# fc2 with the weights stationary, its bias on ScalarE and the result turned back to tokens

## The chip, the core and the metric

The program runs on one core of a Trainium2 chip. A core has five engines that run side by side: TensorE (PE in the profile, with its weight loads as PEld), VectorE (DVE), ScalarE (ACT), GpSimd (POOL) and SyncE (SP), which here issues the transfers of rows. Matmuls write to PSUM, which TensorE cannot read and GpSimd does not touch here; what a matmul leaves there is read by VectorE or ScalarE. The metric is device time in microseconds (us). A matmul has a stationary operand, which is loaded first (a weight load), and a moving one, whose columns run through it.

## What is computed

One Swin block with shifted windows over x of 32 images of 56 x 56 tokens with 128 channels, all in float32:

```python
h = _layernorm(x, norm1_g, norm1_b)
h = roll by (-3, -3), cut into 7 x 7 windows (N = 49 tokens)
q, k, v = (hw @ qkv_w + qkv_b), 16 heads of 8
attn = softmax(q * SCALE @ k.T + relative bias + mask)
ow = (attn @ v) @ proj_w + proj_b, windows put back, roll by (3, 3)
x = shortcut + h
m = _layernorm(xt, norm2_g, norm2_b)
m = gelu(m @ fc1_w + fc1_b, approximate=False)     # 128 -> 512
m = m @ fc2_w + fc2_b                              # 512 -> 128
xt = xt + m
```

The change is about the last two lines.

## The kernel before

A *unit* is 7 rows of two images: 112 partitions (2 x 56 tokens of a row) by 7 rows by 128 channels. One pass of the loop has 4 units, and there are 32 passes, so 128 units. In one unit's slot the engines work on several units at a time: attention of unit j, projection and residual of unit j - 1 and the MLP of unit j - 2. The slot has four groups g = 0 to 3 of four windows each. Every engine has its own instruction stream, written out by hand in the same order of units and groups, and the streams meet at semaphores. Nothing reorders them.

In each group PE does `scores`, `turn_maxima` and `weigh_values` of attention, then `scores_for_max` of two groups ahead, whose row maxima DVE takes (`maxima`). Between these stand the other parts of the layer: fc1 in g = 0 (two chunks H0 and H1 before `scores_for_max`, H2 to H7 after it), the projection and Q and K in g = 1, V and the first half of fc2 (Fa) in g = 2, the turns to channels of xn1 (T1a, T1b) and xn2 (Ta, Tb) and the second half of fc2 (Fb) in g = 3. Halves are 4 and 3 of the 7 rows.

The results of these other parts share three PSUM banks, GB0 to GB2. `general_bank_plan` hands them out round robin in the written order of uses: the use at place i gets bank i modulo 3. A use waits (`wait_bank`) until the use before it in its bank has been read (`gb_free`); its reader waits until it is full (`gb_full`). So which engine must have read what, before PE may go on, follows from the order of the names in the list `unit`.

Before, fc2 makes tokens directly: `gT` (gelu of fc1, channels by tokens) is the stationary operand, in 28 pieces of 112 tokens, and `w2` the moving one with 128 columns. The bank then holds tokens by channels, and DVE adds it to X2 (`mlp_out`, L671), to which POOL has already added the bias of fc2 (`add_fc2_bias`, L417). The adds stand in g = 2 (Fa) and g = 3 (Fb), each behind the maxima of its group. SP stores the finished unit after Fb has been read.

Of the kernel before, what the change touches and what calls it, by code (L numbers as in the profile page):

```python
# [43 lines left out]
UNITS = 4  # L44
# [15 lines left out]
def shape_constants():  # L60
# [9 lines left out]
    k["k_ident"] = np.eye(TOK, dtype=np.float32)  # L70
# [35 lines left out]
def general_bank_plan():  # L106
# [4 lines left out]
    unit = [*hidden, "Pa", "Pb", "Qa", "Qb", "Ka", "Kb", "Va", "Vb", "Fa", "T1a", "T1b", "Ta", "Tb", "Fb"]  # L111
    back = [*((0, x) for x in hidden[:4]), (1, "Pa"), (1, "Pb"), *((0, x) for x in hidden[4:]), (0, "Fa"), (0, "Fb"),
            (1, "Ta"), (1, "Tb"), *((1, x) for x in hidden), (1, "Fa"), (1, "Fb")]
# [11 lines left out]
def swin_program(nc, x, norm1_g, norm1_b, qkv_w, qkv_b, rel_bias_table, proj_w, proj_b, norm2_g, norm2_b,  # L125
# [8 lines left out]
    with ExitStack() as ctx:  # L134
# [10 lines left out]
        perm, ident = sb("perm", [TOK, TOK]), sb("ident", [TOK, TOK])  # L145
# [10 lines left out]
        bproj, bfc2 = sb("bproj", [TOK, C]), sb("bfc2", [TOK, C])  # L156
# [29 lines left out]
        gT = [sb(f"gT{i}", [128, 4, HALVES[i] * TOK]) for i in range(2)]  # L186
        scratch = nc.dram_tensor("bias_scratch", [2, NH, N, N], F32).ap()
# [32 lines left out]
        x_biased, x2_biased = sem("x_biased"), sem("x2_biased")  # L220
# [35 lines left out]

        def wait_all_read(e, s, keys):
# [8 lines left out]
        weight_loads = [  # L266
            (perm[:], k_perm), (ident[:], k_ident), (ident16[:], k_ident16),
# [7 lines left out]
            (bfc2[:], fc2_b.unsqueeze(0).to_broadcast([TOK, C])),  # L275
# [75 lines left out]
        def _(sp):  # L351
# [21 lines left out]
            for j in range(UNITS):  # L373
                wait_apart(sp, *read_count(0, (j, "Pb")))
                load(sp, rows_of(*(divmod(j + 3, UNITS))), (j + 3) % UNITS)
                if j >= 2:
                    wait_apart(sp, *read_count(0, (j, "Fb")))
                    store(sp, rows_of(0, j - 2), j - 2)
            with sp.Fori(1, NS) as s:

                past, rows = addresses(sp, s - 1, (2, 3)), addresses(sp, s, (0, 1, 3))
# [6 lines left out]
            for j in range(2):  # L388
                sp.wait_ge(*read_count(0, ("back", j, "Fb")))
# [6 lines left out]
        def _(pool):  # L396
# [24 lines left out]
            pool.sem_inc(x2_biased, 1)  # L421
# [7 lines left out]
            with pool.Fori(0, NS) as s:  # L429
                for j in range(UNITS):  # L430
# [4 lines left out]
                    add_fc2_bias(past, s * UNITS + (j + 1))  # L435
            normalise(1, X2[UNITS - 1], xn2, NS * UNITS + 1)
            add_fc2_bias(UNITS - 1, NS * UNITS + 1)

        @block.scalar
        def _(act):  # L440
# [59 lines left out]

            act.sem_inc(probs_ready, 2)
# [11 lines left out]
            with act.Fori(0, NS) as s:  # L513
                for j in range(UNITS):
                    odd = (j + 1) % 2
                    for g in range(GROUPS):
# [9 lines left out]
                        if g == 2:  # L526
                            v_out(s, (j, "Va"), 0, odd)
                            v_out(s, (j, "Vb"), 1, odd)
                        if g == 3:
# [3 lines left out]
                            norm2_out(s, (j, "Tb"), 1)  # L533
            for c in range(8):
                hidden(0, ("back", 0, f"H{c}"), c)
            norm2_out(0, ("back", 1, "Ta"), 0)
            norm2_out(0, ("back", 1, "Tb"), 1)
            for c in range(8):
                hidden(0, ("back", 1, f"H{c}"), c)

        @block.vector
        def _(dve):
# [3 lines left out]
            dve.memset(X[3][:], 0.0)  # L546
            dve.memset(X2[2][:], 0.0)
            dve.memset(probs[1][:], 1.0)
# [119 lines left out]
            def mlp_out(s, key, half, buffer):  # L668
                bank, free = wait_filled(dve, s, (*key, "F" + "ab"[half]))
# [13 lines left out]
            with dve.Fori(0, NS) as s:  # L683
                u4 = s * UNITS
                for j in range(UNITS):
                    kinds = window_kinds(s, j)
                    nxt, past, older = (j + 2) % UNITS, (j - 1) % UNITS, (j - 2) % UNITS
                    for g in range(GROUPS):
# [10 lines left out]
                        if g == 0:  # L699
# [240 lines left out]
```

## Time and profile before

| | |
|---|---|
| median of 3 runs | 5044.05 us (5041.2 to 5047.43) |
| the profiled execution | 5056.97 us, span 5055.4 us |
| PE busy | 4777.6 us, 95% |
| DVE busy | 3923.3 us, 78% |
| ACT busy | 3013.0 us, 60% |
| POOL busy | 2346.5 us, 46% |
| chain that ended last | PE 94%, issue 4% |

The span is from the first to the last instruction of one profiled execution; the rows further down are of that execution. A busy share is an average over all stages. The chain follows the work back from the last instruction to whatever released each step.

### The profile page before, as it was taken

What the parts mean: (1) busy time and instruction counts of PE and PEld (TensorE: products, weight loads), DVE (VectorE), ACT (ScalarE), POOL (GpSimd) and SP (SyncE); (2) the same over time, 40 slices, a digit from 0 to 9 for tenths busy, and PEclk for the clock granted to TensorE, in tenths of its full rate; (3) what the DMA queues carried; (4) which work ended last, traced back from release to release, by engine and by line L of the source; (5) the groups of instructions that cost most, each with busy time, mean ns of one, the idle gap of its engine ahead of it and who ended that gap; (6) DMA issues with size and microseconds to landing.
All of it is one profiled execution on the core that took longest, in us unless ns stands there. A gap on an engine that the chain in (4) does not pass through costs nothing.

```text
span 5055.4 us, 226604 instructions
## 1 busy us (share of the span) xinstructions
PE 4777.6 (95%) x96677; PEld 3719.4 (74%) x96677; DVE 3923.3 (78%) x8802; ACT 3013.0 (60%) x4390; POOL 2346.5 (46%) x2336
## 2 busy tenths in 40 slices
PE   3999999999999999999999999999999999999999
PEld 0777777777777777777777777777777777777777
DVE  2887778777778777778777778777787877787776
ACT  0665666666566566566566666665666655665665
POOL 1454445445445444445544444444454544454444
PEclk9999999999999999999999999999999999999999
DMA  1000000000000000000000000000000000000000
GB/s 50 16 25 22 25 23 24 25 24 23 23 24 25 23 24 25 22 25 25 22 25 22 25 25 22 25 22 25 22 25 25 25 22 23 24 25 22 25 25 25
DMA packets 224550, 122.84 MB, mean 24 GB/s; under 512 B 18906, under 2 KB 223210, under 8 KB 223338
## 3 DMA queue, kind: packets, MB, share of 16 engines
q1 hardware_dynamic: 219634, 107.88, 7.4%
q8 instruction: 834, 13.66, 1.1%
q10 hardware_dynamic: 4074, 1.23, 0.1%
q14 instruction: 8, 0.07, 0.0%
HBM read 57.36 MB, written 51.69 MB: 22 GB/s over the span
## 4 chain that ended last, share of the span: by engine, by line
PE 94%; issue 4%; ACTq 1%; DVE 0%; POOL 0%; DMA 0%; ACT 0%; DVEq 0%; POOLq 0%
PE GB L844 16%; PE GB L836 15%; PE PV L818 8%; PE AT L802 8%; PE GB L753 8%; PE PV L812 7%; PE AT L780 7%; PE GB L763 5%; PE GB L827 4%; PE GB L746 4%; PE PV L770 3%; PE AT L790 3%; PE AT L798 3%; ACTq L442 1%; PE AT L734 0%
## 5 line engine op out<-in xcount | busy, mean ns | idle before, releaser
L491 ACT ACTIVATE probs<-probs 113x784 f32<-113x784 f32 x1024 | 878.6, 858 | 1353.3 <-DVE probs L609 1342.5
L403 POOL TENSOR_TENSOR rstd<-vareps,minus_half 112x7 f32<-112x7 f32 x259 | 389.1, 1502 | 2614.1 <-DVE vareps L602 2614.1
L406 POOL TENSOR_SCALAR xn<-X,moments,rstd 112x128 f32<-112x128 f32 x1813 | 1416.6, 799 | 54.9 <-POOL rstd L403 54.9
L609 DVE TENSOR_TENSOR probs<-AT,bias 113x784 f32<-113x784 f32 x1024 | 948.6, 968 | 324.3 <-PE AT L802 324.3
L618 DVE TENSOR_REDUCE mneg<-AT 98x16 f32<-98x784 f32 x1028 | 952.1, 968 | 105.1 <-PE AT L790 73.3
L844 PE MATMUL GB<-w,gT 128*112 128x128 f32 x7280 | 860.0, 276 | 0.0
L844 PEld LDWEIGHTS GB<-w,gT 128*112 128x112 f32 x7280 | 808.5, 177 | 13.7
L836 PE MATMUL GB<-h2T,w 128*128 128x448 f32 (+1 forms) x2080 | 780.7, 519 | 1.1 <-ACT h2T L461 1.1
L633 DVE RECIPROCAL inv<-PV 128x196 f32<-128x196 f32 x513 | 703.4, 1371 | 1.0 <-PE PV L818 1.0
L498 ACT ACTIVATE gT<-GB,bias 128x448 f32<-128x448 f32 (+1 forms) x1040 | 588.8, 587 | 165.3 <-PE GB L836 131.1
L836 PEld LDWEIGHTS GB<-h2T,w 128*128 128x128 f32 x2080 | 384.4, 195 | 248.4 <-issue 126.4
L818 PEld LDWEIGHTS PV<-probs,vb 113*32 113x32 f32 x32832 | 493.2, 114 | 83.7 <-issue 41.3
L818 PE MATMUL PV<-probs,vb 113*32 113x49 f32 x32832 | 507.3, 212 | 29.5 <-issue 26.8
L470 ACT ACTIVATE qs<-GB,part_bias,parts 128x392 f32<-128x392 f32 x516 | 308.5, 680 | 376.3 <-PE GB L753 376.3
L802 PE MATMUL AT<-qs,ks 32*113 32x98 f32 x16384 | 493.6, 258 | 0.0
L802 PEld LDWEIGHTS AT<-qs,ks 32*113 32x113 f32 x16384 | 490.8, 175 | 0.0
L671 DVE TENSOR_TENSOR X<-GB,X 112x512 f32<-112x512 f32 (+1 forms) x260 | 162.4, 625 | 404.9 <-PE GB L844 404.9
L812 PE MATMUL PV<-probs,ones 113*32 113x196 f32 x8208 | 473.5, 348 | 0.0
L780 PE MATMUL AT<-bias_max,ident 98*98 98x392 bf16 (+2 forms) x2568 | 434.8, 298 | 8.7 <-issue 8.7
L753 PE MATMUL GB<-hT,wqkv 128*128 128x392 f32 x1032 | 410.9, 521 | 4.2 <-ACT hT L456 0.9
L627 DVE TENSOR_TENSOR shift<-PV,spread 128x392 bf16<-128x392 f32 x513 | 286.1, 558 | 134.6 <-PE PV L818 133.2
L595 DVE BATCH_NORM_STATS2 stats<-X 112x6 f32<-112x128 f32 x1813 | 373.7, 277 | 7.6 <-POOL xn L406 7.4
(62 smaller groups left out, 5430.1 us busy)
## 6 DMA issues: line engine op xcount, KB each, us to landing
X<-in_x SPq DMA_DIRECT2D x262, 112.0 KB
out_dram<-X SPq DMA_DIRECT2D x256, 112.0 KB
X<-in_x SPq DMA_DIRECT2D x262, 84.0 KB
out_dram<-X SPq DMA_DIRECT2D x256, 84.0 KB
first_hot<-k_hot SPq DMA_DIRECT2D x2, 1200.5 KB
vb<-k_hot SPq DMA_DIRECT2D x2, 384.5 KB
w<-in_L_conv_fc_w ACTq DMA_DIRECT2D x2, 256.0 KB
bias_scratch<-vb SPq DMA_DIRECT2D x2, 150.1 KB, 2.8
```

Of the source, the lines that this page charges most:

```text
L406: last = pool.tensor_scalar(dst[:, t, :], src[:, t, :], moments[i][:, t, 0:1], rstd[i][:, t:t + 1], ALU.subtract, ALU.mult)
L491: nc.scalar.activation(tile, tile, ACT.Exp).then_inc(probs_ready, 1)
L609: dve.tensor_tensor(probs[g % 2][0:ROWS_USED, strips, cols].rearrange("p r (w c) -> p r w c", c=PAIR), AT[0:ROWS_USED, strips, cols].rearr ...
L618: dve.tensor_reduce(mneg[g % 2][:, 2 * p:2 * p + 2, 0:2 * GW], AT[0:PAIR, 2 * p:2 * p + 2, 0:SLOT].rearrange("p r (a k) -> p r a k", k=N), ...
L633: dve.reciprocal(inv[:], PV[:, SLOT // 2:SLOT]).then_inc(den_inverted, 1)
L753: mm(bank[:, 0:SLOT], wqkv[:, w * C:(w + 1) * C], hT[:, half * SLOT:(half + 1) * SLOT], start=True, stop=True).then_inc(full, 1)
L780: mm(AT[0:PAIR, i, cols].rearrange("p (w c) -> p w c", c=PAIR), ident16[:], bias_cols(bias_max, PAIR, of, slice(i, i + 1), copies)[:, 0], ...
L802: last = mm(AT[0:ROWS_USED, i, PAIR * w:PAIR * w + PAIR], ks[odd][rows, GW * g + w, 0:ROWS_USED], qs[odd][rows, GW * g + w, :], start=Fals ...
L812: mm(PV[32 * cg:32 * cg + 32, SLOT // 2:SLOT].rearrange("p (w q) -> p w q", w=GW), ones[0:ROWS_USED, p, :], tiles[:, cg, :, p, :], start=( ...
L818: last = mm(PV[32 * cg:32 * cg + 32, N * w:N * w + N], vb[j % 2][0:ROWS_USED, GW * g + w, left:left + 2 * PHD], tiles[:, cg, w, p, :], sta ...
L836: mm(bank[:, 0:n], w1[:, part * C:(part + 1) * C], h2T[:, t:t + n], start=True, stop=True).then_inc(full, 1)
L844: last = mm(bank[0:TOK, i * C:(i + 1) * C], gT[half][:, c, i * TOK:(i + 1) * TOK], w2[:, c, :], start=(c == 0), stop=(c == 3))
```

## The change

fc2 takes `w2` as the stationary operand and `gT` as the moving one: four matmuls of 448 columns in the first half and four of 336 in the second, which leave channels by tokens. ScalarE adds the bias, now one value per partition, on the way from the bank to a new tile `yT` (`mlp_biased`). TensorE turns `yT` back to tokens, a row of 112 tokens at a time, into another bank (`turn_back`, uses Ya and Yb), and DVE adds that to X2. POOL's bias add goes. The list of bank uses has 24 names in a unit instead of 22. Ya is in g = 3, behind the turns of xn1; Yb is in g = 0 of the next unit, ahead of fc1. DVE's adds move from g = 2 and g = 3 to g = 3 and the next g = 0, both behind the maxima; SP's store of a unit waits for Yb.

```diff
-    unit = [*hidden, "Pa", "Pb", "Qa", "Qb", "Ka", "Kb", "Va", "Vb", "Fa", "T1a", "T1b", "Ta", "Tb", "Fb"]
+    unit = ["Yb", *hidden, "Pa", "Pb", "Qa", "Qb", "Ka", "Kb", "Va", "Vb", "Fa", "T1a", "T1b", "Ya", "Ta", "Tb", "Fb"]
...
             for j in range(UNITS):
+                    wait_apart(sp, *read_count(s, (j, "Yb")))
+                    store(sp, rows[0] if j == 3 else past[j + 1], (j + 1) % UNITS)
                     wait_apart(sp, *read_count(s, (j, "Pb")))
                     load(sp, ahead[j - 1] if j else rows[3], (j + 3) % UNITS)
-                    wait_apart(sp, *read_count(s, (j, "Fb")))
-                    store(sp, rows[j - 2] if j >= 2 else past[j + 2], (j + 2) % UNITS)
...
-            def add_fc2_bias(j, n):
-                pool.wait_ge(normed[1], n)
-                pool.tensor_tensor(X2[j][:], X2[j][:], bfc2[:].unsqueeze(1).to_broadcast([TOK, WS, C]),
-                                   ALU.add).then_inc(x2_biased, 1)
...
+            def mlp_biased(s, key, half):
+
+                bank, free = wait_filled(act, s, key)
+                n = HALVES[half] * TOK
+                nc.scalar.activation(yT[half][:, 0:n], bank[:, 0:n], ACT.Identity, bias=bfc2[:, 0:1],
+                                     scale=1.0).then_inc(free, 1)
...
                         if g == 2:
                             v_out(s, (j, "Va"), 0, odd)
                             v_out(s, (j, "Vb"), 1, odd)
+                            mlp_biased(s, (j, "Fa"), 0)
                         if g == 3:
...
                             norm2_out(s, (j, "Tb"), 1)
+                            mlp_biased(s, (j, "Fb"), 1)
...
                         maxima((g + 2) % GROUPS, group + 2)
                         if g == 0:
+                            mlp_out(s, (j,), 1, (j - 3) % UNITS)
                             dve.wait_ge(x_in[nxt], s * 64 + 64 * (1 + (j + 2) // UNITS))
                             layernorm_stats(0, X[nxt], u4 + (j + 3))
...
-                        if g == 2:
-                            dve.wait_ge(x2_biased, u4 + (j + 1))
+                        if g == 3:
                             mlp_out(s, (j,), 0, older)
-                        if g == 3:
-                            mlp_out(s, (j,), 1, older)
...
+                n = HALVES[half] * TOK
+                for c in range(4):
+                    last = mm(bank[:, 0:n], w2[:, c, :], gT[half][:, c, :], start=(c == 0), stop=(c == 3))
+                last.then_inc(full, 1)
+
+            def turn_back(s, key, half):
+
+                bank, full = wait_bank(pe, s, (*key, "Y" + "ab"[half]))
                 for i in range(HALVES[half]):
-                    for c in range(4):
-                        last = mm(bank[0:TOK, i * C:(i + 1) * C], gT[half][:, c, i * TOK:(i + 1) * TOK],
-                                  w2[:, c, :], start=(c == 0), stop=(c == 3))
+                    last = nc.tensor.transpose(bank[0:TOK, i * C:(i + 1) * C], yT[half][:, i * TOK:(i + 1) * TOK],
+                                               eye[:])
                 last.then_inc(full, 1)
...
                         if g == 0:
+                            if j:
+                                wait_all_read(pe, s, [(j - 1, "Fb")])
+                            else:
+                                wait_last_body_read(pe, s, (UNITS - 1, "Fb"))
+                            turn_back(s, (j,), 1)
                             fc1(s, (j,), (0, 1))
...
                             turn(s, (j,), "T1", xn1, perm[:])
+                            wait_all_read(pe, s, [(j, "Fa")])
+                            turn_back(s, (j,), 0)
```

Three places show what this does to the streams. The first is PE in g = 0 of the second unit of the loop, from the values of attention to the first chunks of fc1 (`h2T,w1`), before:

```order
L818 MATMUL PV<-probs1,vb0 32x49 x32
L836 MATMUL GB1<-h2T,w1 128x448
L836 MATMUL GB2<-h2T,w1 128x448
L780 MATMUL AT<-bias_max,ident16 98x392 x4
L790 MATMUL AT<-ks1,qs1 98x98 x16
L236 REGISTER_ALU
L836 MATMUL GB0<-h2T,w1 128x448
```

and after:

```order
L830 MATMUL PV<-probs1,vb0 32x49 x32
L863 MATMUL GB0<-eye,yT1 112x128 x3
L848 MATMUL GB1<-h2T,w1 128x448
L848 MATMUL GB2<-h2T,w1 128x448
L792 MATMUL AT<-bias_max,ident16 98x392 x4
L802 MATMUL AT<-ks1,qs1 98x98 x16
L238 REGISTER_ALU
L848 MATMUL GB0<-h2T,w1 128x448
```

In both, GB0 at the end is the chunk H2, behind `scores_for_max` (`bias_max` and `ks1,qs1`). The three transposes of Yb (`eye,yT1`) have come in, and they use GB0 right before H2 does. The second place is PE in g = 3, from the turns of xn1 to the second half of fc2, before:

```order
L746 MATMUL GB2<-perm,xn1 128x112 x4
L236 REGISTER_ALU
L746 MATMUL GB0<-perm,xn1 128x112 x3
L780 MATMUL AT<-bias_max,ident16 98x392 x4
L790 MATMUL AT<-ks1,qs1 98x98 x16
L900 REGISTER_ALU
L236 REGISTER_ALU
L746 MATMUL GB1<-ident,xn2 128x112 x4
L746 MATMUL GB2<-ident,xn2 128x112 x3
L236 REGISTER_ALU
L844 MATMUL GB0<-w2,gT1 112x128 x12
```

and after:

```order
L758 MATMUL GB0<-perm,xn1 128x112 x4
L758 MATMUL GB1<-perm,xn1 128x112 x3
L863 MATMUL GB2<-eye,yT0 112x128 x4
L792 MATMUL AT<-bias_max,ident16 98x392 x4
L802 MATMUL AT<-ks1,qs1 98x98 x16
L926 REGISTER_ALU
L238 REGISTER_ALU
L758 MATMUL GB0<-eye,xn2 128x112 x4
L758 MATMUL GB1<-eye,xn2 128x112 x3
L856 MATMUL GB2<-gT1,w2 128x336 x4
```

Ya (`eye,yT0`) has come in, into GB2, and the second half of fc2 uses GB2 next, with 4 instructions in place of 12; before, the bank of that half, GB0, was last used by the second half of the xn1 turns. The third is DVE from its add to X2 in g = 3 (the first row) to the maxima of the next g = 0 (`mneg0<-AT`) and what follows them, before:

```order
L671 TENSOR_TENSOR X2_2<-GB0,X2_2 112x384
L609 TENSOR_TENSOR probs0<-AT,bias 113x784 x2
L627 TENSOR_TENSOR shift1<-PV,spread 128x392
L633 RECIPROCAL inv<-PV 128x196
L644 TENSOR_TENSOR oT0<-PV,inv 128x2x7x7 x2
L649 REGISTER_ALU
L652 COPY oT0<-oT0 128x7x3
L654 COPY oT0<-oT0 128x7x3
L616 REGISTER_ALU
L618 TENSOR_REDUCE mneg0<-AT 98x2x8 x2
L595 BN_STATS stats0<-X3 112x6 x7
```

and after:

```order
L686 TENSOR_TENSOR X2_2<-GB2,X2_2 112x512
L624 TENSOR_TENSOR probs0<-AT,bias 113x784 x2
L642 TENSOR_TENSOR shift1<-PV,spread 128x392
L648 RECIPROCAL inv<-PV 128x196
L659 TENSOR_TENSOR oT0<-PV,inv 128x2x7x7 x2
L664 REGISTER_ALU
L667 COPY oT0<-oT0 128x7x3
L669 COPY oT0<-oT0 128x7x3
L631 REGISTER_ALU
L633 TENSOR_REDUCE mneg0<-AT 98x2x8 x2
L243 REGISTER_ALU
L686 TENSOR_TENSOR X2_2<-GB0,X2_2 112x384
```

The row in g = 3 was the add of half b and is now that of half a, from GB2; the add of half b, from GB0, stands behind the maxima of the next g = 0.

## Rows read from the trace of the kernel before

**Rows 1.** The page: busy line (part 1), ended-last chain by engine (part 4).

```profile
PE 4777.6 (95%) x96677; PEld 3719.4 (74%) x96677; DVE 3923.3 (78%) x8802; ACT 3013.0 (60%) x4390; POOL 2346.5 (46%) x2336
...
PE 94%; issue 4%; ACTq 1%; DVE 0%; POOL 0%; DMA 0%; ACT 0%; DVEq 0%; POOLq 0%
```

**Rows 2.** The chain in order of time, one unit: start us, us, what.

```profile
2497.86 0.28 PE AT L798 x4
...
2500.62 1.70 PE GB L836 x4
2502.32 0.67 PE AT L780 x4
...
2503.33 3.96 PE GB L836 x12
...
2522.87 3.68 PE GB L844 x32
...
2529.32 0.82 PE GB L746 x7
...
2531.14 0.82 PE GB L746 x7
2531.96 2.71 PE GB L844 x24
```

**Rows 3.** Timeline of the same unit, PE's weight loads in fc1: start us, us.

```profile
2503.74 0.19 PEld L836 LDWEIGHTS GB<-h2T,w 128*128 128x128 f32 x1 [0.19 <-ACT gT L498]
2504.11 0.19 PEld L836 LDWEIGHTS GB<-h2T,w 128*128 128x128 f32 x1 [0.19 <-issue]
```

**Rows 4.** The same timeline, DVE and ACT; in brackets idle before and releaser.

```profile
2503.41 1.85 DVE L618 TENSOR_REDUCE mneg<-AT 98x16 f32<-98x784 f32 x2
...
2528.69 1.74 ACT L491 ACTIVATE probs<-probs 113x784 f32<-113x784 f32 x2 [5.53 <-DVE probs L609]
...
2530.45 1.29 ACT L456 ACTIVATE hT<-GB,b,g 128x448 f32<-128x448 f32 x2
...
2531.67 1.85 DVE L618 TENSOR_REDUCE mneg<-AT 98x16 f32<-98x784 f32 x2
2531.71 1.25 ACT L461 ACTIVATE h2T<-GB,b,g 128x448 f32<-128x448 f32 x2
```

**Rows 5.** Groups by line and shape: busy us, mean ns of one, idle before.

```profile
L844 PE MATMUL GB<-w,gT 128*112 128x128 f32 x7280 | 860.0, 276 | 0.0
...
L746 PE MATMUL GB<-ident,xn 112*128 112x112 f32 x903 | 114.8, 267 | 2.1 <-POOL xn L406 2.1
...
L671 DVE TENSOR_TENSOR X<-GB,X 112x512 f32<-112x512 f32 x130 | 89.9, 692 | 248.2 <-PE GB L844 248.2
...
L671 DVE TENSOR_TENSOR X<-GB,X 112x384 f32<-112x384 f32 x130 | 72.5, 558 | 156.7 <-PE GB L844 156.7
```

**Rows 6.** Timeline at a loop turn: start us, us, what.

```profile
2568.31 1.25 ACT L461 ACTIVATE h2T<-GB,b,g 128x448 f32<-128x448 f32 x2
...
2573.82 0.35 PE L798 MATMUL AT<-shift,select 32*128 32x392 bf16 x4 [2.55 <-issue]
...
2577.03 0.54 PE L770 MATMUL PV<-ident,mneg 98*32 98x98 f32 x4 [1.79 <-issue]
...
2577.25 1.63 PE L812 MATMUL PV<-probs,ones 113*32 113x196 f32 x16
...
2580.04 1.77 PE L836 MATMUL GB<-h2T,w 128*128 128x448 f32 x4
```

**Rows 7.** Stretch at that turn: us, busy by engine, granted clock (0.52), DMA.

```profile
2577.00:2580.00 3.00, 2.97 (x84) 2.90 (x84) 0.00 (x0) 2.04 (x2) 0.00 (x0) 0.52 0.02 5
```

**Rows 8.** Span and mean granted clock of the core.

```profile
core 0: 5055.4 us, clock 0.979
```

**Rows 9.** Timeline of PE in the unit before that turn.

```profile
2535.85 0.87 PE L812 MATMUL PV<-probs,ones 113*32 113x196 f32 x16
...
2537.37 1.77 PE L836 MATMUL GB<-h2T,w 128*128 128x448 f32 x4
```

More of the change, by code:

```diff
@@ L186, in swin_program @@
         gT = [sb(f"gT{i}", [128, 4, HALVES[i] * TOK]) for i in range(2)]
+        yT = [sb(f"yT{i}", [128, HALVES[i] * TOK]) for i in range(2)]
         scratch = nc.dram_tensor("bias_scratch", [2, NH, N, N], F32).ap()
@@ L255, in wait_apart, with wait_last_body_read @@
             e.sem_inc(passed[e.engine], 1)
+        def wait_last_body_read(e, s, key):
+            b, n = inside[key]
+            e.wait_ge(gb_free[b], s * n_inside[b] + (n_before[b] + n + 2 - n_inside[b]))
+            e.sem_inc(passed[e.engine], 1)
         def wait_all_read(e, s, keys):
@@ L375, in _ @@
                 load(sp, rows_of(*(divmod(j + 3, UNITS))), (j + 3) % UNITS)
-                if j >= 2:
-                    wait_apart(sp, *read_count(0, (j, "Fb")))
-                    store(sp, rows_of(0, j - 2), j - 2)
+                if j >= 3:
+                    wait_apart(sp, *read_count(0, (j, "Yb")))
+                    store(sp, rows_of(0, j - 3), j - 3)
             with sp.Fori(1, NS) as s:
-                past, rows = addresses(sp, s - 1, (2, 3)), addresses(sp, s, (0, 1, 3))
+                past, rows = addresses(sp, s - 1, (1, 2, 3)), addresses(sp, s, (0, 3))
                 ahead = addresses(sp, (s + 1) & (NS - 1), (0, 1, 2))
                 for j in range(UNITS):
+                    wait_apart(sp, *read_count(s, (j, "Yb")))
+                    store(sp, rows[0] if j == 3 else past[j + 1], (j + 1) % UNITS)
                     wait_apart(sp, *read_count(s, (j, "Pb")))
                     load(sp, ahead[j - 1] if j else rows[3], (j + 3) % UNITS)
-                    wait_apart(sp, *read_count(s, (j, "Fb")))
-                    store(sp, rows[j - 2] if j >= 2 else past[j + 2], (j + 2) % UNITS)
-            for j in range(2):
-                sp.wait_ge(*read_count(0, ("back", j, "Fb")))
+            for j in range(-1, 2):
+                sp.wait_ge(*read_count(0, ("back", j, "Yb")))
                 store(sp, rows_of(NS - 1, j + 2), j + 2)
@@ L668, in mlp_out @@
             def mlp_out(s, key, half, buffer):
-                bank, free = wait_filled(dve, s, (*key, "F" + "ab"[half]))
+                bank, free = wait_filled(dve, s, (*key, "Y" + "ab"[half]))
                 t, n = half * HALVES[0], HALVES[half]
@@ L746, in turn @@
                         last = nc.tensor.transpose(bank[:, i * TOK:(i + 1) * TOK],
-                                                   src[:, half * HALVES[0] + i, :], order[:])
+                                                   src[:, half * HALVES[0] + i, :], order)
                     last.then_inc(full, 1)
@@ L769, in turn_maxima @@
                 for i in range(ROWS):
-                    last = mm(PV[STRIP * i:STRIP * i + STRIP, TURNED], mneg[g % 2][:, i, :], ident[0:PAIR, 0:PAIR],
+                    last = mm(PV[STRIP * i:STRIP * i + STRIP, TURNED], mneg[g % 2][:, i, :], eye[0:PAIR, 0:PAIR],
                               start=True, stop=True)
@@ L862, in _ @@
             pe.wait_ge(normed[0], 2)
-            turn(0, ("front",), "T1", xn1, perm)
+            turn(0, ("front",), "T1", xn1, perm[:])
             for x in ("Va", "Vb", "T1a", "T1b"):
@@ L888, in _ @@
                             pe.wait_ge(normed[0], s * UNITS + (j + 3))
-                            turn(s, (j,), "T1", xn1, perm)
+                            turn(s, (j,), "T1", xn1, perm[:])
+                            wait_all_read(pe, s, [(j, "Fa")])
+                            turn_back(s, (j,), 0)
                         wait_apart(pe, st_drained, 2 * group + 2)
@@ L900, in _ @@
                             pe.wait_ge(normed[1], s * UNITS + (j + 1))
-                            turn(s, (j,), "T", xn2, ident)
+                            turn(s, (j,), "T", xn2, eye[0:TOK, 0:TOK])
                             fc2(s, (j,), 1)
@@ L912, in _ @@
             fc2(0, ("back", 0), 1)
+            wait_all_read(pe, 0, [("back", 0, "Fa"), ("back", 0, "Fb")])
+            turn_back(0, ("back", 0), 0)
+            turn_back(0, ("back", 0), 1)
             pe.wait_ge(normed[1], NS * UNITS + 1)
-            turn(0, ("back", 1), "T", xn2, ident)
-            wait_read(pe, 0, ("back", 1, "Ta"))
-            wait_read(pe, 0, ("back", 1, "Tb"))
+            turn(0, ("back", 1), "T", xn2, eye[0:TOK, 0:TOK])
+            wait_all_read(pe, 0, [("back", 1, "Ta"), ("back", 1, "Tb")])
             fc1(0, ("back", 1), range(8))
@@ L919, in _ @@
             fc2(0, ("back", 1), 1)
+            wait_all_read(pe, 0, [("back", 1, "Fa"), ("back", 1, "Fb")])
+            turn_back(0, ("back", 1), 0)
+            turn_back(0, ("back", 1), 1)
 _INS = ["x"] + ["L0_conv_" + n for n in (
```

33 lines of the change are left out of this document (19 added, 14 removed).

## The prediction

> **What bounds the kernel now.** I read the busy line of the page, the chain that ended last by engine, the chain in order of time over one unit, and then DVE and ACT in the timeline of the same unit. TensorE is busy 95% and the chain is 94% TensorE [rows 1]: whatever PE has to do or wait for is paid in full, and time of the other engines is paid only where PE waits for it. In order of time the chain of the unit from 2495 to 2537 us is PE alone, piece after piece [rows 2], so these pieces can be added like coins. There are 128 units (32 passes of the loop, 4 each). Where the loop turns PE stands still, 2.55 us and soon after 1.79 us [rows 6].
>
> A unit has four groups, g = 0 to 3. I follow two places: the second half of fc1 in g = 0 (2503.33 to 2507.29), and the xn2 turns with fc2 half b in g = 3 (2531.14 to 2534.67) [rows 2].
>
> **PE's own work.** *Half a of fc2, g = 2.* Before: 16 matmuls, each two passes of 128 columns, 3.68 us on the chain [rows 2]. After: 4 matmuls, 8 passes of 448 columns. fc1 has this shape: its weight loads start 0.37 us apart [rows 3], so 8 passes are 3.0; and the four fc1 passes that hand over to another shape take 1.70, 0.2 more than 4 x 0.37 [rows 2]. So 3.2: saved 0.48. *Half b, g = 3.* Before 2.71. After, 8 passes of 336 columns: of fc1's 3.96 us for 12 passes, four of 448 take 1.5, which leaves 0.31 for each of the other eight; by columns it would be 0.28. 8 x 0.28 + 0.2 = 2.44: saved 0.27. *Added:* 7 transposes of the result. Seven turns are 0.82 us [rows 2], so 0.47 for half a and 0.35 for half b. Sum: +0.07 us in a unit, or -0.34 without the handovers. On work alone the change is worth about nothing.
>
> The row of the existing turns gives 267 ns as the mean of one [rows 5], but seven take 0.82 on the chain: they overlap. The Trainium skill ("TensorE: Matmul & The Clock Gate", section "Part 4: PE-mode transpose") says that a transpose in one kernel's context took about 275 ns, which it puts down mostly to access latency. By that rule seven would be 1.93 us instead of 0.82 and the change 140 us worse, an estimate; the chain of this kernel speaks against it.
>
> **The banks, where I see the cost.** The three banks GB0 to GB2 go round in the written order of uses. With 22 uses in a unit, the bank of H2 (third chunk of fc1) was last used by Fb, and that of Fb by T1b, which ScalarE reads. With 24 uses both meet a result that DVE reads: H2 follows Yb, and Fb follows Ya. DVE adds Ya and Yb to X2 only after the maxima of the same group, and these need PE's scores_for_max, which PE issues just before H2 and before the xn2 turns. PE's matmuls run in order; behind the blocked H2 stand the rest of fc1 and the scores of g = 1, behind the blocked Fb the scores of the next unit, and for those all of DVE and ACT waits.
>
> *g = 0.* In the row of before, scores_for_max ends at 2503.33 and H2 starts at once [rows 2]. DVE's maxima begin at 2503.41 and take 1.85 [rows 4]; then comes the add of half b, 0.56 [rows 5]. So H2 starts 0.08 + 1.85 + 0.56 = 2.49 us after scores_for_max. With the three transposes of Yb (0.35) in front, g = 0 is 2.84 us longer.
>
> *g = 3.* T1 ends at 2530.14; Ya to 2530.61; scores_for_max takes 1.01 (2502.32 to 2503.33 in g = 0), to 2531.62; the xn2 turns 0.82, to 2532.44 [rows 2]. Their banks are those of T1a and T1b, which ACT has read by 2531.74 (2530.45 + 1.29, with the first half read earlier) [rows 4]: no wait there to speak of. DVE is held by its own chain: its maxima start at 2531.67 as before and last 1.85, the add of half a takes 0.69 [rows 4, 5]: 2534.21. PE waits 1.77, then runs half b, 2.44, to 2536.65; before it was done at 2534.67 (2531.96 + 2.71). So +1.98 us.
>
> A unit: 2.84 - 0.48 + 1.98 = 4.34 us; 128 units: +556 us.
>
> **Loop turn.** PE's instruction stream passes the turn after ACT has read the xn2 turns. Before, that was 2569.56 (2568.31 + 1.25) and the next matmul came 4.26 later, 2.55 after PE had run dry [rows 6]. After, ACT is about 0.47 later (Ya) while fc2 ends 1.98 later, so 1.5 of the 2.55 is covered: 31 x 1.5 = -47 us.
>
> **Clock.** At this turn PE idles 2.55 and 1.79 us with 1.4 between, and then the granted clock is 0.52 for some 3 us [rows 6, 7]. The pieces L812 and L818 take 2.79 us there from start to start against 1.52 in the unit before (2577.25 to 2580.04, 2535.85 to 2537.37) [rows 6, 9]: 1.3, with L770 some 1.4. From above: the mean clock of 0.979 [rows 8] is 0.021 x 5055 = 106 us lost in 32 turns, 3.3 each. The change puts 1.77 and 2.49 us of idle into every unit, with 2.44 + 2.76 (scores and values, 2497.86 to 2500.62) + 0.35 + 1.70 + 1.01 = 8.3 us of work between [rows 2]. Whether a pause of this size alone lowers the clock is not in these rows; 2.49 is next to the 2.55. Bounds: 0, and 3.3 in each of the 96 units that don't end in a turn (317 us). I take the near row, one fall at 1.4 in each of those: +134 us.
>
> **Edits at nothing.** POOL's bias add (L417) goes; POOL is 46% busy [rows 1] and PE does not wait for it. ACT gets two Identity passes, 1.25 us together by L461: Fa's falls into the 5.53 us that ACT stands idle before the probabilities of g = 3 [rows 4], Fb's into its wait for the next scores; Fb is read by some 2537.4, and PE comes to Yb only after 2.76 us of scores and values, at 2539.4. Without that cover it would be 1.25 x 128 = 160 us. DVE's adds are the same, in other groups. SP's store of a unit goes out one group later and stands ahead of the load of the next rows, whose own wait (Pb) ends later still. The end of the program has the longer path fc2, bias, transpose, add twice: +3 us.
>
> **Sum.** The profiled execution took 5056.97 (span 5055.4 [rows 8]), 13 over the median of 5044.05. 5057 + 556 - 47 + 134 + 3 = 5703; against the median 5690.
>
> **Rivals.**
> *Clock holds.* The two stalls are there, but PE's pauses are too short or too far apart to lower the clock. For it: at the turn two pauses stand close together, here one by itself. Against: the longer one is about as long as the first of the turn. 5690 - 134 = 5556.
> *Clock falls at both stalls, or for longer.* 3.3 us in 96 units: 5690 + 317 - 134 = 5873. Against: there are 8 us of dense work between the stalls.
> *Transposes don't overlap.* At the 268 ns of the row, seven are 1.88 instead of 0.82; x 128 = +136: 5826. The chain, where seven take 0.82, speaks against it. (By the Trainium skill's section on PE-mode transpose, named above, it would be about the same, an estimate.)
> *One stall only.* If DVE's chain in g = 3 closes up because it no longer adds in g = 2, PE's wait for Ya goes: 5690 - 134 - 227 (128 x 1.77) = 5329. Against: DVE waits for PE's scores there, not for its own queue.
> *The bank waits cost nothing, PE's work decides* (other side). If DVE had released Yb and Ya by the time PE wants the banks, only the work is left: 5044 + 128 x 0.07 = 5053, or 5000 with -0.34. It decides when DVE is done within 0.1 us of scores_for_max, that is, if the maxima stood behind the adds; the order puts them ahead.
>
> **Chances.** Forecast 0.47 (own range 5610 to 5790), clock holds 0.26, both fall 0.12, transposes 0.03, one stall 0.07, work decides 0.05. I give the range 5530 to 5860, which takes in the first two and the lower part of the third. A difference of 0.2% (10 us) is about what a measurement here can tell; faster than that needs the last rival at its good end: 0.03; within it 0.02; slower 0.95.
>
> **What would show it.** In the changed profile DVE's add (now L686) should stand first among what PE waits for, at L848 (about 2.5 us, 128 times) and at L856 (about 1.8 us, 128 times); the fc2 rows should shrink from 860 [rows 5] to some 700 us busy; the mean clock should fall below 0.979 (to 0.95 or so if I am right, unchanged if the clock holds); the first idle at the loop turn should fall from 2.55 to about 1. If PE has no waits on DVE there, the central step is wrong; if they are there with other lengths, the DVE sums are.

## The result, and the profile after

The changed kernel takes 5704.9 us (median of four runs, 5688.8 to 5719.9) against 5042.6: a ratio of 1.1313 [1.1280, 1.1346], slower by 662 us. The forecast was 5690, slower by 646, from two new waits of TensorE and a lower clock. The waits came at the length worked out; the clock cost more than forecast, and savings that were not foreseen hid that miss: that the total came so close is partly luck.

The page of the kernel after, parts 1 and 4 (busy us, share of the span, instructions; then the chain that ended last by engine):

```profile
PE 4973.4 (87%) x92390; PEld 3453.6 (60%) x92390; DVE 3904.8 (68%) x8805; ACT 3166.4 (55%) x4650; POOL 2072.7 (36%) x2207
...
PE 77%; DVE 15%; issue 7%; ACTq 1%; POOL 0%; DVEq 0%; DMA 0%; ACT 0%; POOLq 0%
```

DVE does as much as before, yet holds 15% of the chain, where it held none [rows 1]. What PE waits for (line, releaser: us in total, times, longest us):

```profile
PE GB L848 <- DVE X L686: 311.4, 129, 2.4
PE GB L856 <- DVE X L686: 226.5, 128, 1.8
...
PE PV L782 <- issue: 37.4, 31, 1.5
...
PE AT L810 <- issue: 29.0, 37, 2.3
```

L848 is fc1, L856 fc2, L686 the add of the MLP's result to X2. A row that ends in "issue" is idle time for which the trace names no releaser. The last row is the idle at the loop turn; before, it was

```profile
PE AT L798 <- issue: 83.6, 39, 3.0
```

Together the two waits are 538 us. In the timeline of one unit (start us, duration, engine, line, operation, tiles; in brackets the idle before it and what ended that):

```profile
2708.83 0.40 PE L802 MATMUL AT<-ks,qs 32*98 32x98 bf16 x16
...
2709.28 1.86 DVE L633 TENSOR_REDUCE mneg<-AT 98x16 f32<-98x784 f32 x2
2711.05 0.55 DVE L686 TENSOR_TENSOR X<-GB,X 112x384 f32<-112x384 f32 x1
...
2711.65 5.73 PE L848 MATMUL GB<-h2T,w 128*128 128x448 f32 x12 [2.42 <-DVE X L686]
...
2739.86 0.60 PE L863 MATMUL GB<-eye,yT 128*112 128x128 f32 x4
...
2741.40 0.89 PE L758 MATMUL GB<-eye,xn 112*128 112x112 f32 x7
2741.57 1.84 DVE L633 TENSOR_REDUCE mneg<-AT 98x16 f32<-98x784 f32 x2
...
2743.34 0.68 DVE L686 TENSOR_TENSOR X<-GB,X 112x512 f32<-112x512 f32 x1
...
2744.07 2.53 PE L856 MATMUL GB<-gT,w 128*128 128x336 f32 x8 [1.78 <-DVE X L686]
```

Read it downwards, twice: PE ends scores_for_max, DVE runs the maxima over these scores, then the add that reads the bank, and only then PE goes on. The maxima are those of [rows 4], in the same place; what is new is that a PE matmul stands behind them. The fourth row also shows the second cost: the twelve passes of fc1 that took 3.96 [rows 2] take 5.73 after the wait. Stretches around it (window, its us, then busy us with instructions of PE, PEld, DVE, ACT and POOL, granted clock, DMA share, GB/s):

```profile
2703.00:2709.00 6.00, 6.00 (x149) 4.07 (x151) 4.11 (x7) 3.67 (x5) 0.00 (x0) 1.00 0.01 3
2709.00:2712.00 3.00, 0.58 (x17) 0.40 (x12) 2.97 (x8) 1.03 (x2) 0.00 (x0) 1.00 0.00 0
2712.00:2716.00 4.00, 4.00 (x9) 2.20 (x8) 1.71 (x13) 1.81 (x3) 1.81 (x2) 0.62 0.36 100
2716.00:2720.00 4.00, 4.00 (x128) 2.96 (x127) 1.49 (x2) 3.39 (x5) 4.00 (x6) 0.95 0.02 4
```

The clock is full up to the wait, 0.62 on average right behind it (mostly 1.2 GHz instead of 2.4), and back afterwards. Over the whole span:

```profile
core 0: 5718.0 us, clock 0.949
```

That is 0.051 x 5718 = 292 us lost where [rows 8] have 106. The trace's record of the clock has 34 stretches at 1.2 GHz before (214 us) and 156 after (584 us); 75 of these begin behind the wait at L856 and 68 behind the one at L848.

For the whole path I cut the timelines of both kernels at the starts of PE's pieces, took the mean of each piece over 127 units, and laid the record of the clock over them (time lost = (1 - granted clock) x stretch):

| us in a unit, start to start | before | after | difference | of it clock | forecast |
|---|---|---|---|---|---|
| second part of scores_for_max in g = 0 (its 16 score matmuls), with the wait of H2 | 0.33 | 2.82 | +2.49 | +0.03 | +2.49 |
| turning Yb back | 0 | 0.40 | +0.40 | +0.02 | +0.35 |
| rest of fc1 (H2 to H7) | 3.96 | 4.89 | +0.93 | +0.94 | clock |
| fc2 half a | 3.68 | 3.21 | -0.47 | 0 | -0.48 |
| turning Ya back | 0 | 0.44 | +0.44 | 0 | +0.47 |
| xn2 turns, with the wait of Fb | 0.73 | 2.66 | +1.93 | +0.03 | +1.77 |
| fc2 half b, with the loop turn | 3.47 | 3.64 | +0.17 | +0.97 | -0.64, clock |
| scores, values, first of fc1 in g = 0, behind the turn | 5.41 | 4.90 | -0.51 | -0.54 | 0 |
| all other pieces | 20.64 | 20.42 | -0.22 | 0 | 0 |
| unit | 38.22 | 43.38 | +5.16 | +1.45 | +5.05 |

The forecast's +5.05 has 1.05 (134/128) for the clock in it, and 3 us of the end.

### The profile page after: what moved, and what is told of

The parts are those of the page before. It is cut to its first block, busy times and chain, and to the rows that moved or that the text cites. A ratio compares the mean times of both kernels' runs of the same rounds, so it can differ in the third digit from the quotient of the medians.

```text
span 5718.0 us, 216627 instructions
## 1 busy us (share of the span) xinstructions
PE 4973.4 (87%) x92390; PEld 3453.6 (60%) x92390; DVE 3904.8 (68%) x8805; ACT 3166.4 (55%) x4650; POOL 2072.7 (36%) x2207
## 4 chain that ended last, share of the span: by engine, by line
PE 77%; DVE 15%; issue 7%; ACTq 1%; POOL 0%; DVEq 0%; DMA 0%; ACT 0%; POOLq 0%
PE GB L856 15%; PE GB L848 15%; PE AT L814 7%; PE GB L765 7%; DVE mneg L633 6%; PE PV L830 5%; PE PV L824 5%; PE AT L792 5%; PE GB L775 5%; PE GB L839 4%; DVE inv L648 3%; PE AT L810 3%; PE PV L782 3%; DVE X L686 2%; DVE probs L624 2%
## 5 line engine op out<-in xcount | busy, mean ns | idle before, releaser
L848 PE MATMUL GB<-h2T,w 128*128 128x448 f32 (+1 forms) x2080 | 868.7, 569 | 312.6 <-DVE X L686 311.4
L856 PE MATMUL GB<-gT,w 128*128 128x448 f32 (+1 forms) x2080 | 875.5, 572 | 226.5 <-DVE X L686 226.5
L848 PEld LDWEIGHTS GB<-h2T,w 128*128 128x128 f32 x2080 | 435.9, 220 | 612.9 <-DVE X L686 328.7
L856 PEld LDWEIGHTS GB<-gT,w 128*128 128x128 f32 x2080 | 439.7, 222 | 530.4 <-DVE X L686 253.7
L505 ACT ACTIVATE yT<-GB,bfc 128x448 f32<-128x448 f32 (+1 forms) x260 | 152.8, 588 | 889.8 <-PE GB L856 889.8
L830 PEld LDWEIGHTS PV<-probs,vb 113*32 113x32 f32 x32832 | 469.4, 111 | 46.1 <-issue 3.7
L830 PE MATMUL PV<-probs,vb 113*32 113x49 f32 x32832 | 475.7, 209 | 1.9 <-issue 0.4
L824 PE MATMUL PV<-probs,ones 113*32 113x196 f32 x8208 | 458.9, 340 | 0.0
L792 PEld LDWEIGHTS AT<-bias_max,ident 98*98 98x98 bf16 x2568 | 274.9, 124 | 100.7 <-issue 57.1
```

The source lines that it names most:

```text
L792: mm(AT[0:PAIR, i, cols].rearrange("p (w c) -> p w c", c=PAIR), ident16[:], bias_cols(bias_max, PAIR, of, slice(i, i + 1), copies)[:, 0], ...
L824: mm(PV[32 * cg:32 * cg + 32, SLOT // 2:SLOT].rearrange("p (w q) -> p w q", w=GW), ones[0:ROWS_USED, p, :], tiles[:, cg, :, p, :], start=( ...
L830: last = mm(PV[32 * cg:32 * cg + 32, N * w:N * w + N], vb[j % 2][0:ROWS_USED, GW * g + w, left:left + 2 * PHD], tiles[:, cg, w, p, :], sta ...
L848: mm(bank[:, 0:n], w1[:, part * C:(part + 1) * C], h2T[:, t:t + n], start=True, stop=True).then_inc(full, 1)
L856: last = mm(bank[:, 0:n], w2[:, c, :], gT[half][:, c, :], start=(c == 0), stop=(c == 3))
```

## The experiments

**Theory (A).** The work of PE is a wash. The loss is the order of DVE's queue: the banks go round so that H2 meets Yb's bank and Fb meets Ya's, and DVE releases both only behind the maxima; the idle then lowers the clock. **Rivals.** (B) The new fc2 form, its turns or the longer path cost something by themselves. (C) The waits cost their length and the clock hardly anything. (D) Whichever engine reads the result, it is the add's late place in the program that hurts. The first four runs undo the late add at both places, at each place alone, and put the wait alone into the kernel before. Each ratio is to the kernel before, timed anew beside the runs: 5056.7 us for e1 to e4, 5071.4 for e5 to e8, 5054.4 for e9 to e11. Across these three groups the ratios are compared, not the times.

**Both adds ahead of the maxima** (e1; the fc2 form as in the change):

```diff
  shift_rows((g + 1) % GROUPS, group + 1)
+ if g == 0:
+     mlp_out(s, (j,), 1, (j - 3) % UNITS)
  invert_sums(group)
  ...
+ if g == 3:
+     mlp_out(s, (j,), 0, older)
  maxima((g + 2) % GROUPS, group + 2)
  if g == 0:
-     mlp_out(s, (j,), 1, (j - 3) % UNITS)
  ...
- if g == 3:
-     mlp_out(s, (j,), 0, older)
```

> The changed kernel with DVE's two adds moved ahead of the maxima of their group: half b in g = 0 right behind the shift rows, half a in g = 3 right before the maxima. Nothing else differs. Theory (the two bank waits and the clock falls behind them are the whole loss): the waits of PE on DVE's add go from 311 and 226 us to under 15 each, the mean clock returns to 0.97 to 0.98, and the time falls from 5705 to about 5000 (4975 to 5050), since the change's own PE work is then about 0.3 us a unit less than before. Rival (the loss lies in the new work itself: transposes that don't overlap, or the longer way over ACT): the time stays above 5300.

Measured: 5081.8 us, ratio 1.0052 [1.0035, 1.0069], and of PE's waits for L686 one of 0.9 us is left. Of the 662 us some 636 are gone with two moved calls, and no matmul was changed: net of what the new form saves, (B) can hold at most the 25 us left. The forecast of this run, about 5000, was still missed on the slow side, outside its range. It had put the new work at 0.3 us a unit less than the old; in the pieces the fc2 matmuls save 0.82 (medians: half a 3.68 to 3.21, half b 2.81 to 2.46) and the seven turns cost 0.82 (0.44 and 0.38), so nothing was left to gain. The clock of e1, and then the first row of PE's waits, the loop turn:

```profile
core 0: 5081.2 us, clock 0.979
```

```profile
PE AT L811 <- issue: 93.5, 44, 3.1
```

The clock is that of before [rows 8]. The idle at the turn is 93.5 against 83.6 us: here nothing covers it, and PE comes to it sooner.

**Only the add of half b early** (e2, the first half of that diff) and **only the add of half a early** (e3, the second half):

> The changed kernel with only the add of half b (Yb, g = 0) moved ahead of the maxima; the add of half a stays behind them. Theory: PE's wait at H2 (311 us) goes, that at fc2's second half (226 us) stays. If the clock falls after that shorter wait as often as it does now (75 falls behind 128 such waits), the time is about 5310 (5270 to 5350) at a mean clock of 0.96 to 0.97; if it needs both waits in a unit, about 5230 at 0.975 or more. Rival (new work is the loss): no more than 100 us gained on 5705.

> The changed kernel with only the add of half a (Ya, g = 3) moved ahead of the maxima; the add of half b stays behind them. Theory: the wait at fc2's second half (226 us) goes, that at H2 (311 us) stays. With the clock falling after the longer wait as often as now (68 behind 129), about 5400 (5360 to 5440) at 0.96 to 0.97; with a clock that holds, about 5310. The gains of this kernel and of the one with half b early should add up to that of the one with both, unless the clock needs both waits. Rival (new work is the loss): no more than 100 us gained on 5705.

Measured: e2 5260.2, 1.0410 [1.0384, 1.0436]; e3 5569.4, 1.1009 [1.0986, 1.1032]. PE's wait for DVE and the mean clock, of e2 and then of e3:

```profile
PE GB L857 <- DVE X L686: 226.7, 128, 1.8
```

```profile
core 0: 5252.1 us, clock 0.977
```

```profile
PE GB L848 <- DVE X L686: 311.6, 129, 2.4
```

```profile
core 0: 5567.9 us, clock 0.951
```

Each run keeps one wait at its old length. The wait of 1.8 us costs 178 us over e1 and the one of 2.4 us costs 488, though as waits they stand 227 to 312. The clock makes the difference. With the 2.4 us wait alone the clock falls behind 94 of the 128 waits and 273 us are lost instead of 107 in e1; with the 1.8 us wait alone it falls behind 44 of 128, and 121 are lost: about 70 us behind the wait, less about 57 that are no longer lost behind the turn. The short wait also buys back idle of the turn (93.5 to 33.8 us). So e2 fell a little under the range given for a clock that falls as often as in the kernel after, and e3 far over its own: there the clock's price had been put too low. That speaks against (C). The two costs nearly add up: each wait with what its clock costs is worth 3.6% and 9.6% of the time before (e2 and e3 over e1), both together 12.6% (the kernel after over e1).

**The wait alone, in the kernel before** (e4):

```diff
  if g == 0:
+     wait_apart(pe, sm_drained, 2 * group + 6)
      fc1(s, (j,), range(2, 8))
```

This is the old fc2, and fc1's third chunk waits for the same maxima, though no bank demands it.

> The kernel before, with fc2 as it was, and one wait added: in g = 0 PE goes on to H2 only when DVE has done the maxima of that group. This is the wait at H2 alone, without the add behind it and without any of the change's work. Theory: PE stands 1.9 to 2.0 us in each of 128 units, 250 us, and with falls of the clock behind half of the waits at 1.4 us each another 90: about 5380 (5330 to 5420); with a clock that holds about 5290. Rival (a wait here is filled by other engines catching up, the loss comes from the new work): within 50 us of 5043.

Measured: 5416.1, 1.0712 [1.0693, 1.0731], inside the expectation. PE's first wait, and the clock:

```profile
PE GB L836 <- DVE mneg L618: 279.5, 128, 2.3
```

```profile
core 0: 5424.4 us, clock 0.958
```

A wait of 280 us makes the kernel 359 us slower, with nothing of the change in it: the clock falls behind 72 of the 128 waits, and 228 us are lost instead of 106. So a wait of this size costs 1.3 times its length here and 1.6 times in e3 (488/312).

**The add of half a earlier still** (e5): e1 had left 0.89 us for the xn2 turns against 0.73 before, the rest of the wait for Ya. Here its add stands between invert_sums and heads_out. Against e1:

```diff
  invert_sums(group)
+ if g == 3:
+     mlp_out(s, (j,), 0, older)
  heads_out(...)
  ...
- if g == 3:
-     mlp_out(s, (j,), 0, older)
  maxima((g + 2) % GROUPS, group + 2)
```

> Both adds ahead of the maxima as in the run with both early, and the add of half a one step earlier still, between the reciprocal and the heads of g = 3. In that run PE's turns of xn2 with the start of fc2's second half take 0.90 us instead of 0.73, the only piece of a unit that is longer than the new work explains; I put it down to the rest of the wait for the add of half a. Theory: 0.17 x 128 = 22 us less than with both early, so about the time of the kernel before (ratio 0.997 to 1.003): the change's PE work is worth nothing, -0.82 us for fc2 and +0.82 for seven transposes. Rival (the 0.17 us is something else, such as ScalarE reading the xn1 turns late): ratio stays at 1.005.

Measured: 5086.0, 1.0032 [1.0019, 1.0044]. The piece is back at 0.73, as intended, and the kernel is still not faster than before. PE at the turn, e1 and then e5:

```profile
2729.85 2.53 PE L857 MATMUL GB<-gT,w 128*128 128x336 f32 x8
...
2735.42 0.52 PE L811 MATMUL AT<-shift,select 32*128 32x392 bf16 x4 [3.04 <-issue]
```

```profile
2732.15 2.44 PE L857 MATMUL GB<-gT,w 128*128 128x336 f32 x8
...
2737.91 0.35 PE L811 MATMUL AT<-shift,select 32*128 32x392 bf16 x4 [3.32 <-issue]
```

PE gains 0.25 us in a unit over e1 (the xn2 turns 0.16, half b 0.09), 32 us in all. Some 10 us of it come back at the turn; the explanation, which e9 tests below, is that the instruction stream reaches the turn when ACT has read the xn2 turns, and no earlier fc2 shortens that. Most of the rest comes back as other idle without a releaser (19 us at L776, L831 and L783). The turn and V (L776) in e5, and V before:

```profile
PE AT L811 <- issue: 103.6, 41, 3.4
...
PE GB L776 <- issue: 43.3, 64, 1.3
```

```profile
PE GB L763 <- issue: 8.9, 21, 0.7
```

Against the kernel before, e5 idles 20 us more at the turn and 34 us more in V, so the turn is not all that holds it back. Why V idles more was not settled.

**The result turned back in bf16** (e6). yT and the unit matrix are bf16 and the turns are plain matmuls, so the MLP's result is rounded to bf16, which the kernel before doesn't do:

```diff
- last = nc.tensor.transpose(bank[0:TOK, i * C:(i + 1) * C], yT[half][:, i * TOK:(i + 1) * TOK],
-                            eye[:])
+ last = mm(bank[0:TOK, i * C:(i + 1) * C], yT[half][:, i * TOK:(i + 1) * TOK], ident16[:],
+           start=True, stop=True)
```

> As e5_both_adds_earlier, with yT and the unit matrix of the turn back in bf16, as plain matmuls; the MLP's result is rounded to bf16 before it is added to the residual. Theory: TensorE is still the bound and the seven transposes (0.82 us a unit) shrink to about half, so 35 to 55 us less than e5: ratio to the kernel before 0.989 to 0.994. Rival (the turn back is bound by its weight loads, not by the passes): no more than 15 us gained.

Measured: 5050.8, 0.9959 [0.9946, 0.9973], 35 us under e5. The turns of Ya go from 0.44 to 0.23 us and those of Yb from 0.43 to 0.24, 0.40 in a unit or 51 us; the rest is lost elsewhere. The difference lies at the edge of what was expected, the ratio just above it.

**Yb turned back behind fc1, its add late** (e7). The bank list and PE's order change, so that Yb's bank is next wanted well after the maxima; its add stands even later than in the change, behind the layernorm statistics too. Half a is as in e5. Of the diff, the bank list:

```diff
- unit = ["Yb", *hidden, "Pa", "Pb", ...]
+ unit = [*hidden, "Yb", "Pa", "Pb", ...]
```

> Half a as in e5_both_adds_earlier. Half b: its transposes stand behind fc1 in g = 0 instead of ahead of it, Yb stands behind the hidden chunks in the list of bank uses, and DVE's add stands behind the maxima and the layernorm statistics of that group, so later than in the changed kernel. H2 then follows Fb in its bank, which ScalarE reads. Theory (what counts is which engine must release the bank of the next use, not that the add stands behind the maxima): no wait of PE on DVE's add at H2, ratio to the kernel before 0.997 to 1.008. Rival (an add behind the maxima is itself too late, whatever the bank): ratio 1.04 or more.

Measured: 5094.5, 1.0048 [1.0032, 1.0063], as expected, and no wait at H2. A late add does no harm as long as no bank of an early matmul hangs on it: (D) falls.

**The waits filled with work** (e8). To price the clock by itself, PE runs useless matmuls of the same length while it would stand still; they write to a free PSUM tile that nobody reads:

```diff
+ wait_apart(pe, heads_done, group + 2)
+ fill(10)
  fc1(s, (j,), range(2, 8))
  ...
+ wait_apart(pe, heads_done, group + 2)
+ fill(8)
  fc2(s, (j,), 1)
```

> The changed kernel, its two bank waits untouched, with matmuls of no use put into them (10 ahead of H2, 8 ahead of fc2's second half, each two passes of 112 columns, about 0.19 us each, into the bank PV that is free there; nothing reads them). The waits are as long as before but PE works in them, so this measures the clock alone. Theory: the changed kernel's profile has 584 us at half clock against 218 in the kernel with both adds early, which costs at most 183 us; with the waits filled the mean clock goes to 0.975 or more and the time falls by 130 to 190 us from the changed kernel, to a ratio of 1.094 to 1.107 with the kernel before. Rival (the low clock costs nothing here, since PE waits for DVE anyway): the ratio stays at 1.125 to 1.14.

Measured: 5633.6, 1.1109 [1.1092, 1.1126]: by the ratios 103 us come back, fewer than the 130 to 190 expected, and the ratio lies above its range too. PE in one unit, and the run's clock:

```profile
2703.26 2.48 PE L869 MATMUL PV<-w 128*128 128x112 f32 x20
2705.77 4.03 PE L848 MATMUL GB<-h2T,w 128*128 128x448 f32 x12
...
2734.97 1.95 PE L869 MATMUL PV<-w 128*128 128x112 f32 x16
2736.88 2.53 PE L856 MATMUL GB<-gT,w 128*128 128x336 f32 x8
```

```profile
core 0: 5635.7 us, clock 0.986
```

The passes of fc1 are back at about 4.0 us, so their 5.73 was the clock, as the run shows. In the means H2 to H7 come to 3.94 (4.89 after), fc2 half b with the turn to 2.98 (3.64), and the clock loses nothing in either, where it lost 0.94 and 0.98 us: 246 us in 128 units. Most of this is given back in other pieces. Behind the turn, the turns of Yb included, the clock loses 0.61 us in a unit again (0.29 after, 0.80 before), 42 us; the idle at the turn is 63.6 us instead of 29.0; and the values idle once more for no releaser that the trace names, here (first row) and in the kernel after (second row, from its groups: busy us, mean ns, idle before, of it 0.4 us without a releaser):

```profile
PE PV L830 <- issue: 45.0, 99, 0.8
```

```profile
L830 PE MATMUL PV<-probs,vb 113*32 113x49 f32 x32832 | 475.7, 209 | 1.9 <-issue 0.4
```

Before, the same line idled so for 26.8 us:

```profile
PE PV L818 <- issue: 26.8, 65, 0.7
```

The values of g = 1 took 1.24 us before, 0.83 after and 1.20 here. An empty wait takes these idles away and a full one brings them back; why they exist was not settled.

**The loop turn** (e9, e10, e11). PE waits at the end of each unit until ACT has read the xn2 turns (Ta, Tb). Moved into the next unit's g = 0, ahead of what needs it, the wait no longer stands before the turn; the four other names in it go. e9 is e5 with this edit, e10 the kernel before with it, e11 is e6 with it (so its MLP result is rounded too):

```diff
  if g == 0:
-     if j: wait_all_read(pe, s, [(j - 1, "Fb")])
+     if j: wait_all_read(pe, s, [(j - 1, x) for x in ("Ta", "Tb", "Fb")])
  ...
  fc2(s, (j,), 1)
- wait_all_read(pe, s, [(j, x) for x in ("Va", "Vb", "T1a", "T1b", "Ta", "Tb")])
```

> As e5_both_adds_earlier, with PE's last wait of a unit (ScalarE has read the turns of xn2) moved from the unit's end to the next unit's start, ahead of fc1 where it is needed. In e5 PE idles 3.17 us on the mean at the 32 loop turns, against 2.60 in the kernel before, and this is where I look for the 16 us by which e5 is slower than before: fc2's second half is shorter and PE runs dry earlier, while the turn is passed only after that wait. Theory: the turn is passed about 0.8 to 1.0 us earlier, 25 to 35 us less than e5: ratio to the kernel before 0.996 to 0.999. Rival (the idle is the fetch after the turn alone, whenever the wait ends): no more than 8 us gained.

> The kernel before with the same wait moved, so that what this edit is worth by itself can be set against e9. Theory: there fc2's second half keeps PE busy longer behind the wait, so less is to be gained: 0.3 to 0.5 us a turn, 10 to 16 us: ratio 0.997 to 0.999. Rival: as much as in e9 or more, 0.994 or less.

> As e6_bf16_turn_back (the MLP's result rounded to bf16 before the residual add) with the same wait moved. Theory: the gains add up, 25 to 35 us below e6: ratio to the kernel before 0.989 to 0.992. Rival: no more than 8 us below e6 (ratio 0.994 to 0.996).

Measured: e9 4991.2, 0.9873 [0.9858, 0.9889]; e10 5037.2, 0.9964 [0.9950, 0.9977]; e11 4982.3, 0.9853 [0.9835, 0.9871]. e9 and e11 gained more than expected, e10 a shade more. The waits and the clock of e9, then of e10:

```profile
PE AT L811 <- issue: 50.6, 39, 1.8
```

```profile
core 0: 4990.2 us, clock 0.990
```

```profile
PE AT L804 <- issue: 65.5, 47, 2.4
```

```profile
core 0: 5041.0 us, clock 0.981
```

In e9 the turn's idle falls by 53 us from e5 and the lost clock from 107 to 50, another 57; some 20 of the 110 come back at L783, and the spans differ by 91 (the ratios by 80 us). The expectation had counted the idle alone. In e10 the idle falls by only 18 us and the clock hardly moves. Between equals, both with the wait moved, the changed fc2 is 46 us (0.9%) faster than the old: 4991 to 5037. That is the change without its bank waits, and e9 beats both kernels, in full precision. The lead is mostly the clock's: by the two clock rows e10 loses 96 us to the low clock and e9 50, which is as much as the whole lead. PE's own work is only 0.12 us in a unit (15 us) shorter, and V idles 34 us more. Why the clock falls less in e9 was not tested; its idle at the turn is the shorter one.

## Why the prediction was right, and where it was not

*The two waits: right, as mechanism and size.* Forecast 2.49 and 1.77 us; as waits they measure 2.41 (311.4/129) and 1.77 (226.5/128), as pieces 2.49 and 1.93 more than before. The chain DVE maxima, then add, then bank was read off [rows 4, 5]; e1 removes it and takes 636 of 662 us away. e4 shows that such a wait costs its length and more without the change (359 us for a wait of 280).

The Trainium skill ("Perfetto Trace Analysis", section "Identifying Performance Opportunities", its paragraph on consistent bubbles) says that one gap repeated on the engine that ought to be saturated can mean that the next tile finds no memory. The trace agrees, with 129 waits of 2.4 us at one line; the remedy here was no further bank (all runs have three) but the order in which DVE releases them.

*PE's own work: right for half a and the turns, half b saves a little more.* Half a -0.47 (forecast -0.48); the turns +0.44 and +0.40 (0.47 and 0.35). Half b with the loop turn, without the clock, goes from 3.46 to 2.66, -0.80 where -0.64 was forecast. In units without a fall of the clock and without a turn, half b itself takes 2.46 where 2.44 was forecast, but 2.81 from start to start before, where the forecast had 2.71 from the chain: -0.35 instead of -0.27. The sum over the four pieces is +0.02 us in a unit, a wash, as forecast (+0.07).

*The loop turn: right.* 83.6 to 29.0 us is -54.6, forecast -47.

*The clock: the right effect, mis-sized.* Forecast 134 us, as one fall of 1.4 us in each of 96 units, and the fall at the turn left as it was. Measured: 0.94 + 0.98 = 1.92 us in a unit behind the two waits, 246 us, and 0.54 us in a unit less behind the turn, 69 us; together 1.45 in a unit, 185 us, which the mean clocks confirm (292 - 106). Two steps failed. "One fall in each unit without a turn" is too few, and 1.4 us is too little: the clock fell behind 143 of 257 waits, at 1.7 us each (246/143), and units with a turn were not spared (it fell behind 20 of their 32 waits at L856). And a unit's clock was taken as a sum of the old and the new, where most of the old loss went together with the turn's idle (29.0 us left); in e8, with 63.6 us of idle there, 0.61 us in a unit are lost behind it again. The 8.3 us of work between the two waits is no reason in either direction: in e3 and e4 the 2.4 us wait is the only one of its unit, and the clock falls all the same.

The Trainium skill ("TensorE: Matmul & The Clock Gate", section "A second HAM failure mode: psum-queue depth-cycling") tells of a kernel that cycles through PSUM banks, where short idles of PE between groups of matmuls let the clock go back and forth between its two levels. The trace agrees, with 143 of its 156 stretches at 1.2 GHz behind waits for banks; by the page the rival in which the clock falls at both stalls would have had more weight.

*Edits at nothing: mostly right, and a saving missed.* No wait for the added ACT passes, POOL or the store shows among PE's waits. Pieces that the change does not touch came out 0.22 us in a unit shorter, 28 us, beside the 69 behind the turn: the values of g = 1 alone lose 0.41, about half of it as idles without a releaser go (L818 26.8 us before, L830 0.4 after), and others gain, as V does with such idles (L763 8.9 us before, L775 30.0 after). So 646 against 662 is closer than its parts, which is luck: behind the waits the clock took 112 us more than forecast, and the pieces behind the turn (69), the untouched ones (28) and half b with the turn (20) gave about as much back; the xn2 turns with the wait of Fb took 17 more.

*What would show it: one sign wrong.* fc2 was to shrink from 860 to some 700 us busy. Groups of the kernel after and of e5:

```profile
L856 PE MATMUL GB<-gT,w 128*128 128x448 f32 x1040 | 425.4, 552 | 0.0
...
L856 PE MATMUL GB<-gT,w 128*128 128x336 f32 x1040 | 450.4, 593 | 226.5 <-DVE X L686 226.5
```

```profile
L857 PE MATMUL GB<-gT,w 128*128 128x448 f32 x1040 | 425.4, 552 | 0.0
...
L857 PE MATMUL GB<-gT,w 128*128 128x336 f32 x1040 | 317.1, 448 | 0.0
```

It is 875.8 after and 742.5 in e5. Half a is the same to the digit; half b, with fewer columns, is dearer than half a in the kernel after, where the clock is often low behind the wait. A busy time is a measure of work only at one clock.

*The rivals.* "Clock holds" (5556) and "falls at both" (5873) lie on either side of the result; the truth falls between the forecast and the second. "Transposes don't overlap" is out: four turns take 0.44 us, where four of the mean duration would be 1.13. "One stall only" (5329) did not happen, and its price was wrong: e3, which has just that stall, takes 5569, as the clock stays low with it and the turn's credit goes. "Work decides" (5000 to 5053) was given the point from which it decides, the adds ahead of the maxima; e1 and e5 put them there and come to 1.0052 and 1.0032, a little above the upper end of that case (1.002), as PE idles longer at the turn and in V.

## What to carry to other kernels

When a change adds uses to a ring of buffers, count the ring anew and ask for each use which engine frees that buffer and what stands ahead in that engine's queue; here two adds behind the wrong instruction turned a change that is worth -0.9% to +0.3% (e9 over e10, where the clock makes the gain, and e5) into a loss of 13%. A repeated wait of the engine that bounds the kernel can cost more than its length if its clock falls with it (488 us for 312 in e3), and less where it covers another idle (178 for 227 in e2): price the pieces behind the wait too. And when pieces get shorter but the time doesn't, look for the place where the engine stands anyway, here the loop turn, and move the wait that holds it.

## What the hardware showed that was not expected

- A single wait of 2.2 to 2.4 us with dense work on both sides lowers the clock in most cases (94 of 128 in e3, 72 of 128 in e4), one of 1.8 us in a third of them (44 of 128 in e2). In the kernel after 75 falls stand behind the shorter wait and 68 behind the longer: shared otherwise, but in sum (143) about those of the two alone (138).
- PE's idles without a releaser can vanish when PE waits elsewhere (26.8 to 0.4 us at the values) and return when that wait is filled with matmuls (45.0 us).
- The loop turn costs PE about 3.2 us of idle when nothing covers it (e5, mean), and 1.6 when the wait ahead of it is moved (e9).
